# TensorE's register loads in the message loop of a graph network: four values at a time instead of eight

## The diff under test

The loads of places and row numbers fetch 4 registers instead of 8, and are issued for every 4 slots instead of every 8: the places of the next four at slot 1 of four, the row numbers at slot 3. The loads of clears fetch 4 instead of 8, every 12 slots instead of every 24, two slots ahead of their first use. The table, the matmuls, the waits and the other engines are as before.

```diff
--- before.py
+++ after.py
@@ -1265,7 +1265,7 @@
     BUFS = 4
     HALVES = MSLOTS // M_PART
     QUADS = MSLOTS // 4
-    AHEAD = 8
+    FOUR = 4
     CHUNKS = [(w, min(M_CHUNK, M_WINDOWS - w)) for w in range(0, M_WINDOWS, M_CHUNK)]
     with ExitStack() as ctx:
         hot = ctx.enter_context(nc.sbuf_tensor(fresh(nc, "hot_m"), [P, BUFS, M_PART, H * M_NODES], F32))
@@ -1347,35 +1347,36 @@
                     pe.wait_ge(s["cleared"], 1)
                     pe.wait_ge(s["ones"], 1)
 
-                    def sums_at(n):
-                        return load(0, n * M_PE, M_PART, mybir.EngineType.PE, BANKS * BANK - AGG)
-
-                    def rows_at(n):
-                        return load(0, n * M_PE + M_PART, M_PART, mybir.EngineType.PE, (M_PART - 1) * (C + 1))
+                    def sums_at(m):
+                        return load(0, m // M_PART * M_PE + m % M_PART, FOUR, mybir.EngineType.PE, BANKS * BANK - AGG)
+
+                    def rows_at(m):
+                        return load(0, m // M_PART * M_PE + M_PART + m % M_PART, FOUR, mybir.EngineType.PE,
+                                    (M_PART - 1) * (C + 1))
 
                     def clears_at(j):
-                        return load(96, j, min(AHEAD, M_MOVES - j), mybir.EngineType.PE, (BANKS - 1) * BANK)
+                        return load(96, j, min(FOUR, M_MOVES - j), mybir.EngineType.PE, (BANKS - 1) * BANK)
 
                     sums_next, rows_next, clear_next = sums_at(0), rows_at(0), clears_at(0)
                     for m in range(MSLOTS):
                         n, u = m // M_PART, m % M_PART
-                        if u == 0:
+                        if m % FOUR == 0:
                             sums_now, rows_now = sums_next, rows_next
-                        elif n + 1 < HALVES and u == 2:
-                            sums_next = sums_at(n + 1)
-                        elif n + 1 < HALVES and u == 4:
-                            rows_next = rows_at(n + 1)
+                        elif m % FOUR == 1 and m + 3 < MSLOTS:
+                            sums_next = sums_at(m + 3)
+                        elif m % FOUR == 3 and m + 1 < MSLOTS:
+                            rows_next = rows_at(m + 1)
                         j = m // M_BANK
-                        if m % (AHEAD * M_BANK) == 0:
+                        if m % (FOUR * M_BANK) == 0:
                             clear = clear_next
-                        elif m % (AHEAD * M_BANK) == AHEAD * M_BANK - 2 and j + 1 < M_MOVES:
+                        elif m % (FOUR * M_BANK) == FOUR * M_BANK - 2 and j + 1 < M_MOVES:
                             clear_next = clears_at(j + 1)
                         if u == 0:
                             pe.wait_ge(s["loaded"][n % BUFS], 16 * (n // BUFS + 1))
                             pe.wait_ge(s["hot"], n + 1)
                         last = nc.tensor.matmul(
-                            acc[:, bass.ds(sums_now[u], AGG)], hot[:, n % BUFS, u, :],
-                            from_h[:, n % BUFS, bass.ds(rows_now[u], C + 1)],
+                            acc[:, bass.ds(sums_now[u % FOUR], AGG)], hot[:, n % BUFS, u, :],
+                            from_h[:, n % BUFS, bass.ds(rows_now[u % FOUR], C + 1)],
                             start=False, stop=False, skip_group_check=True)
                         if m % M_BANK == M_BANK - 1 or m == MSLOTS - 1:
                             last.then_inc(s["used"], 1)
@@ -1383,7 +1384,7 @@
 
                                 pe.wait_ge(s["taken"], j - (BANKS - 2) + 1)
                             nc.tensor.matmul(
-                                acc[:, bass.ds(clear[j % AHEAD], M_BANK * AGG)],
+                                acc[:, bass.ds(clear[j % FOUR], M_BANK * AGG)],
                                 c.zeros[:, 0:P], c.zeros[:, 0:M_BANK * AGG], start=True, stop=True,
                                 skip_group_check=True)
```

## What the kernel has to compute

```python
for i in range(L):                       # L = 2
    xl = (x @ Wl + bl).reshape(n, H, C)  # H = 4, C = 128
    xr = (x @ Wr + br).reshape(n, H, C)
    s = leaky_relu(xl[src] + xr[dst], 0.2)
    e = einsum('ehc,hc->eh', s, att)
    ex = exp(e - segment_max(e, dst)[dst])
    alpha = ex / segment_sum(ex, dst)[dst]
    out = segment_sum(alpha[:, :, None] * xl[src], dst)   # the message loop, per head
    ...
```

## Baseline

| | before |
|---|---|
| median of 3 runs, us | 3313.18 (3310.93 to 3313.19) |
| profiled execution, us | 3312.05 |
| its span, us | 3310.3 |
| TensorE matmul busy (PE) | 2537.8 us, 77% |
| VectorE busy (DVE) | 2276.4 us, 69% |
| ScalarE busy (ACT) | 924.3 us, 28% |
| L1376, matmuls of the message loop | 1984 records, 340.7 us busy, 76.8 us idle before them, 53.7 of it "issue" |
| L1376, their weight loads (PEld) | 281.8 us busy, 142.4 us idle before them, 136.7 of it "issue" |

### Its profile

One profiled execution on the slowest core, in us unless ns is written; L12 is line 12 of the kernel. 1 busy time (PEld: TensorE's weight loads), 2 busy tenths in 40 slices (PEclk: granted clock), 3 DMA queues, 4 the chain that ended last, 5 costly groups with the idle time before them and its releaser, 6 DMA issues. The chain is left out here.

```text
span 3310.3 us, 51982 instructions
## 1 busy us (share of the span) xinstructions
PE 2537.8 (77%) x12613; PEld 1546.1 (47%) x12613; DVE 2276.4 (69%) x10961; ACT 924.3 (28%) x2133; POOL 815.8 (25%) x856
## 2 busy tenths in 40 slices
PE   3775894878888888378757888888837884979898
PEld 2443783334444444166634444444425664444444
DVE  5667567868888888844687888888895448242223
ACT  2775891500000001133333000000012332333232
POOL 0000000056666665000003666666620000000000
PEclk8998897889999999699978999999978997989999
DMA  0000600388888886165425888888815542500100
GB/s 25 1 1 3 262 1 22 108 261 284 279 276 287 274 285 218 31 173 161 105 75 182 284 280 283 280 282 282 283 56 135 162 130 61 233 1 7 34 0 20
DMA packets 395805, 507.12 MB, mean 153 GB/s; under 512 B 29035, under 2 KB 331494, under 8 KB 394118
## 3 DMA queue, kind: packets, MB, share of 16 engines
q0 software_dynamic: 66560, 274.39, 24.5%
q1 hardware_dynamic: 327714, 227.61, 23.7%
q10 hardware_dynamic: 1252, 1.80, 0.2%
HBM read 409.08 MB, written 94.61 MB: 152 GB/s over the span
## 5 line engine op out<-in xcount | busy, mean ns | idle before, releaser
L939 POOL DMA_INDIRECT rows<-row_table,idx x832 | 791.3, 951 | 788.3 <-POOLq L134 314.5
L990 PE MATMUL z_ps<-xr,hot_ta 128*128 x2496 | 687.0, 385 | 213.7 <-DVE rows L1033 172.8
L1001 PE MATMUL z_ps<-rows,ident 128*128 128x256 f32 x1664 | 571.0, 425 | 4.8 <-issue 2.6
L990 PEld LDWEIGHTS z_ps<-xr,hot_ta 128*128 128x128 bf16 x2496 | 242.4, 97 | 516.3 <-issue 412.9
L2122 PE MATMUL dense_ps<-cnt,h 128*128 128x512 f32 (+1 forms) x1050 | 416.8, 555 | 84.8 <-ACT cnt L2080 81.1
L1033 DVE SCALAR_TENSOR_TENSOR rows<-rows,att_all 128x128 f32<-128x128 f32 x1664 | 422.9, 290 | 47.1 <-remote 33.5
L1033 DVE SCALAR_TENSOR_TENSOR rows<-z_ps,att_all 128x128 f32<-128x128 f32 x1664 | 409.4, 281 | 13.6 <-issue 13.4
L1059 DVE TENSOR_TENSOR rows<-z_ps,rows 128x256 f32<-128x256 f32 x832 | 348.4, 419 | 102.0 <-PE z_ps L1001 66.4
L1376 PE MATMUL acc_m<-xr,hot_m 128*128 x1984 | 340.7, 292 | 76.8 <-issue 53.7
L1376 PEld LDWEIGHTS acc_m<-xr,hot_m 128*128 128x128 f32 x1984 | 281.8, 194 | 142.4 <-issue 136.7
L2080 DVE CAST cnt<-counts 128x512 f32<-128x512 uint16 (+1 forms) x261 | 103.1, 397 | 330.6 <-PE dense_ps L2122 307.1
(11 more groups left out here) (398 smaller groups left out, 3112.5 us busy)
## 6 DMA issues: line engine op xcount, KB each, us to landing
xr<-kept_rows SPq DMA_DIRECT2D x124, 512.0 KB
kept_rows<-rows SPq DMA_DIRECT2D x416, 128.0 KB
spread_a<-rel_rows SPq DMA_DIRECT2D x208, 128.0 KB
counts_line<-counts SPq DMA_DIRECT2D x1, 19550.0 KB
counts<-counts_line SPq DMA_DIRECT2D x6, 3200.0 KB
rows<-row_table,idx POOLq DMA_INDIRECT x832
row_table<-xl_ring SPq DMA_DIRECT2D x50, 258.0 KB
rows<-row_table SPq DMA_DIRECT2D x32, 320.0 KB
```

The lines of the kernel that those rows point to most:

```text
L939: nc.gpsimd.indirect_dma_start(out=rows[:, u, :], out_offset=None, in_=table, in_offset=bass.IndirectOffsetOnAxis(ap=c.idx[:, n:n + 1], ax ...
L990: nc.tensor.matmul(ps[:, n % Z, :], hot, tile[:, m, 0:HC], start=m == 0, stop=False, skip_group_check=True)
L1001: nc.tensor.matmul(ps[:, n % Z, HALF_C:HC], c.ident[:, :], rows[:, n % ROWS, HALF_C:HC], start=False, stop=True, skip_group_check=True).th ...
```

## Expected

TensorE's own sequencer was taken to bound the message loop; 4.67 loads a half at 0.38 us cost 1.77 us against 1.05 to 1.1, so 0.7 us more for each of 124 halves, 87 us: 3400 us, range 3350 to 3440.

## On the chip

Slower: a run takes 1.6% more time than it did.

| | before | after |
|---|---|---|
| median, us | 3311.89 (8 runs) | 3361.63 (7 runs) |
| ratio after / before | | 1.0155, 95% interval 1.0144 to 1.0166 |
| span of the profiled execution, us | 3310.3 | 3363.1 |

The change makes the kernel 49.7 us slower by the medians. The 8 runs of the kernel before include the 3 of the earlier table. The ratio is that of the runs compared with each other; the two medians alone would give 1.0150.

The account below looks back on a forecast made before the run.

Parts of the forecast that it names:

- The bound: Message loop: TensorE sets the pace, limited by its own sequencer at 0.41 us a slot; the other engines have room.
- The direction: Whole kernel: doubling the register loads to 4.67 a half makes it slower, by 87 us; chance of slower 0.91.
- The length of a load of 4: TensorE's register loads in the message loop: estimated at 517 ns for 4 values, against 597 ns for 8.
- The hidden part: Message loop: a load holds up TensorE's stream and only some 0.15 us of it is hidden.
- the prediction's own strongest way to be faster: Message loop: queued work covers 0.33 us of each load, leaving 0.19 us; about 3285 us, chance of faster 0.06.

## Review

### Why the prediction was right in direction and its 87 us too large beside 49.7

**The main cause.** In the message loop TensorE's sequencer sets the time, and no other record of it stands within a register load's time. A load costs its duration, about 77 ns plus 65 ns a value (337 ns for 4, 597 for 8, and 1111 where one load of 16 stood in place of two of 8), and 58 ns behind it. Fetching the same values in fours doubles the number of loads, so the fixed 0.135 us is paid 145 times more in each layer, 19.6 us; and it doubles the switches between the table's two rows, where about 0.17 us is added to the load from the other row and again to the load back, 42 times more a layer, 7 us. The sum is 27 us a layer. Less waiting for data and other small gaps take 1.3 us of it back, and a layer's loop grew by 25.2 us (from 211.9 to 237.1 on average, from its first matmul to its last). The two loops together grew by 50.3 us, which accounts for the measured 49.7 us (3311.89 to 3361.63).

**The bound was right.** The prediction said that TensorE's own sequencer limits the loop, not VectorE, ScalarE, the DMA or the clock. The gaps between its items show it: one slot's register operation follows that of the slot before after 143 ns, and one behind a load comes 58 ns after the load's end, in nearly all cases. The Trainium skill, page "Advanced Engine Details and Errata", section "Sequencer and Instruction Queues", says of a control instruction that other engine instructions can be read and queued while it executes. For a register load this trace shows no such overlap: TensorE's sequencer has no record until 57 to 58 ns after the load's end, though the matmuls already queued run on. What follows a load here is always an operation on registers, a semaphore wait or another load, so no run shows whether an instruction without registers could pass it.

**The direction was right.** More loads of the same values make it slower; 49.7 us slower was measured and 87 forecast; the 3361.63 us lie in the stated range of 3350 to 3440. That they do is partly luck, as the next three points show.

**The length of a load of 4 was wrong.** It was estimated at 517 ns, along a line from SyncE's load of 2 values (476 ns) to TensorE's of 8 (597 ns). It took 337 ns. The two engines' loads do not lie on one line; TensorE's own, 4, 8 and 16 values long, do. The trace of the kernel before had the answer: in an earlier loop over the edges TensorE loads 4 values at a time from another table, in 335 ns (min/median/max below).

```profile
L970 PEldq TENSOR_LOAD <-slot_tile x208: 329/335/1017, 667.8 to 2413.8; - x104
```

The Trainium skill's page "DMA: Bandwidth & Descriptors", section "Latency and other measured facts", gives a floor of about 600 ns for a tensor_load; here 337 ns was measured for 4 values, so 600 ns is no floor for it.

**The hidden part was wrong as well.** The prediction took the array's pace (0.28 us a slot) as what the loop would take without loads, and concluded that about 0.15 us of each load of 597 ns was hidden, and nearly as much of a shorter one. By that reckoning a load of 337 ns would have cost 0.19 us, and the kernel would have ended near 3285 us, the prediction's own strongest way to be faster. In fact nothing is hidden: without loads the sequencer would need about 0.20 us a slot (0.143, a third of 0.120, and an eighth of 0.106), less than the array, and with loads the array waits for it. A load's apparent cost to the array (medians in the trace before: 0.47 us for a load two slots after the last, 0.25 us after six) shows only where the sequencer's slack was used up. In the kernel before, moving the two loads of a half to four slots from each other left the time where it was (ratio 1.0004, 0.9993 to 1.0014), and in the changed kernel, setting the loads of 4 in pairs left it at 1.016. The errors went in opposite directions. Worked out for both layers, 0.18 us too much for each of some 580 loads takes 104 us off the forecast 87. Nothing hidden in 290 more loads adds 40 (0.14 us each), the 58 ns behind each of them 17, the row changes 15, and shorter waits and gaps take 3 off: 52 us, where the loops grew by 50.3.

**Two terms were missing.** The 58 ns behind each load were not in the sum, and neither was the change of table row, although the trace before had a load of 771 ns among those of 597. With the clear positions moved to the row of the other values, the loads took 331 ns (median) and the kernel was 1.0083 of before instead of 1.0155. With the clears alone put back to eights it was 1.0096: somewhat over a third of the loss lay in the clear positions (fixed part and row changes), and the rest in the loads of places and row numbers.

**The spread did nothing.** Of the two halves of the change, the splitting cost the whole 1.5%, and the spreading gained nothing that the runs can show: with loads of 8 it changed the time by 0.04%, with an interval of 0.1% to either side.

What stays open is why a load takes 0.17 us more when TensorE moves between partitions 0 and 96 of this table. Alternation alone is not the cause: in a count of edges earlier in the kernel before, TensorE alternates between partitions 0 and 1 of two tables, and its loads of 4 values take 332 ns there (median, at most 346). The partition and the distance were not told apart.

### What to carry to other kernels

Where an engine's stream has register loads, add up what the sequencer does (the steps between its own records, the loads' whole length, the gap behind them) and compare it with the loop's time, before reading anything into the array's idle gaps. If the sum is the loop, only fewer or cheaper sequencer items help: fetch values in fewer, longer loads (one of 16 in place of two of 8 gave a ratio of 0.9952), keep them in one table row where a move between rows shows as longer loads (here that was worth 12.5 us a layer), and don't spend effort on where the loads stand. Take a load's length from the engine that will run it: another part of the same kernel may already have one of the right size.

### What the runs showed of the hardware

- TensorE's load of registers from SBUF took 337 ns for 4 values, 597 for 8 and 1111 for 16: some 65 ns a value and 77 ns fixed. SyncE's load of 2 took 476 ns, far above that line.
- Alternating between partitions 0 and 96 of one table added about 0.17 us to the load at each switch (331 to 509 ns for 4 values, 593 to 766 ns for 8); with all values in partition 0 the longest load of a 100 us stretch was 384 ns, against 514. Alternating between partitions 0 and 1 of two tables added nothing to the loads of 4 (332 ns).
- No record of TensorE's sequencer stood within a register load's time, and the next one began 57 ns or more after its end (median 58 ns, 574 cases of a load before a slot).
- PE's busy time can rise while work per microsecond falls: of 80 us, 68.41 us for 454 matmul records before, 72.03 us for 404 after.
